# Expert outputs added into a DRAM table by the scatter, in place of a combine at the end

### What is the reference?

```python
    x = x + y @ wo.T                                   # attention
    flat = _rmsnorm(x, ln2_w).reshape(-1, Cx)
    probs = jax.nn.softmax(flat @ router_w.T, axis=-1)
    tp, ti = jax.lax.top_k(probs, TOPK)                # TOPK = 2 of NE = 8
    tp = tp / (jnp.sum(tp, axis=-1, keepdims=True) + 1e-09)
    weights = jnp.sum(tp[..., None] * jax.nn.one_hot(ti, NE, dtype=flat.dtype), axis=1)
    out = jnp.zeros_like(flat)
    for e in range(NE):
        hh = jax.nn.silu(flat @ w1[e].T) * (flat @ w3[e].T)
        out = out + weights[:, e:e + 1] * (hh @ w2[e].T)
    return x + out.reshape(Bx, Tx, Cx)
```

### What was edited?

The target of the scatter becomes a DRAM table with one row for each token and 512 rows more for rows that only fill up a block. SyncE stores x to it during the `at_` stage, group by group. The scatter adds to it, so a token's two rows land in the same place; a block's scatters wait for those of the block before. The gates travel with the rows, and ScalarE multiplies by them as it copies from PSUM. VectorE makes the row numbers of each block. The loads, the combine and the stores behind the loop are gone; one DMA copies the table to the output. The last gate step now writes into the packed rows and the first send waits for it. The plan of the `at_` stage has other times.

```diff
+        sum_dram = nc.dram_tensor("sum3", [B * N + GRAPHS * 128, C], F32).ap()
+        sum_by_token = sum_dram[0:B * N, :].rearrange("(b n) c -> n b c", n=N)
...
-            [lambda i, g: dve_.tensor_tensor(gates3[:, :, graphs(i, g)], gsm[g][:, 9:11, 0:GRAPHS],
-                                             row3(g, 0, 12).unsqueeze(1).to_broadcast([128, 2, GRAPHS]), ALU.mult), []],
+            [lambda i, g: dve_.tensor_tensor(packed[g][:, :, :, C + 1], gsm[g][:, 9:11, 0:GRAPHS],
+                                             row3(g, 0, 12).unsqueeze(1).to_broadcast([128, 2, GRAPHS]), ALU.mult),
+             [("at_ids", 0)]],
...
-                if not first(i):
-                    act.wait_ge(sem["xnt_psum"], upto(PH_AT, i, g) - 2)
+                act.wait_ge(sem["xnt_psum"], upto(PH_AT, i, g) - 2)
...
-                pool.wait_ge(sem["at_ids"], nth_group(i, g, 1, 1))
+                pool.wait_ge(turn("gate_step", g), gate_at(ONE_N + TWO_N, AT_N, i, g, 17))
...
-                act_.activation(y_out[at[1] % 4], y_bank(at[1])[:, :], ACT.Copy).then_inc(sem["big_yc"], 1)
+                for q in range(GRAPHS):
+                    gate = rows_in[at[1]][:, q * ROW3 + C + 1:q * ROW3 + C + 2]
+                    ins = act_.activation(slot(y_out[at[1] % 4], q), slot(y_bank(at[1]), q), ACT.Copy, scale=gate)
+                ins.then_inc(sem["big_yc"], 1)
...
             def scatter(b):
                 pool.wait_ge(sem["big_yc"], b + 1)
-                if b >= 2:
-                    pool.wait_ge(turn("big_scat", b % 2), b // 2 * GRAPHS * 16)
+                pool.wait_ge(sem["big_where"], b + 1)
+                if b:
+                    pool.wait_ge(turn("big_scat", (b - 1) % 2), (b + 1) // 2 * GRAPHS * 16)
+                else:
+                    pool.wait_ge(sem["stored"], GROUPS * 16)
                 for q in range(GRAPHS):
-                    where = rows_in[b % STEP3][:, q * ROW3 + C:q * ROW3 + C + 1].bitcast(U32)
-                    pool.indirect_dma_start(y_dram, bass.IndirectOffsetOnAxis(ap=where, axis=0),
+                    where = where3[:, b % STEP3, q:q + 1]
+                    pool.indirect_dma_start(sum_dram, bass.IndirectOffsetOnAxis(ap=where, axis=0),
                                             y_out[b % 4][:, q * C:(q + 1) * C], None,
-                                            bounds_check=2 * REGION3 - 1, oob_is_err=False)\
+                                            compute_op=ALU.add)\
                         .then_inc(turn("big_scat", b % 2), 16)
...
+            def places(at):
+
+                dve.wait_ge(sem[f"big_rows{at[1] % 4}"], every(at, 4, 16))
+                if before(at, STEP3):
+                    dve.wait_ge(turn("big_scat", at[1] % 2), every(before(at, STEP3), 2, 16 * GRAPHS))
+                names = rows_in[at[1]].rearrange("p (q r) -> p q r", r=ROW3)[:, :, C].bitcast(U32)
+                dve_.tensor_tensor(where3[:, at[1], :], names, nowhere3[:, :], ALU.min).then_inc(sem["big_where"], 1)
...
                 multiply(at, 1)
+                places(at)
...
             multiply(LAST, 2)
-            combine(dve)
...
-        AT_EVERY = 21.98
+        AT_EVERY = 22.67
...
+            for n in range(GROUPS):
+                sp.wait_ge(sem["x_new"], x_phase_done(PH_AT) + n + 1)
+                sp.dma_start(sum_by_token[:, n * GRAPHS:(n + 1) * GRAPHS, :], x[:, n * GRAPHS:(n + 1) * GRAPHS, :])\
+                    .then_inc(sem["stored"], 16)
+            sp.wait_ge(sem["stored"], GROUPS * 16)
             for k in range(2):
                 sp.wait_ge(turn("big_scat", k), BLOCKS3 // 2 * GRAPHS * 16)
-            c = NG * GRAPHS
-            y_parts = y_dram.rearrange("(c b p) n -> c p b n", c=2, p=128)
...
+            sp.dma_start(out.rearrange("(k b) n c -> k (b n c)", k=16),
+                         sum_dram[0:B * N, :].rearrange("(k r) c -> k (r c)", k=16)).then_inc(sem["stored"], 16)
+            sp.wait_ge(sem["stored"], (GROUPS + 1) * 16)
```

More of the change, by code:

```diff
@@ L89 @@
 mha_av mha_raw mha_rt mha_inv mha_o ln_shift two_h1 two_r1 two_h2 two_r2 two_gb two_mul at_var at_root
[L90 to L96, removed]
+at_shift at_score at_max at_exp at_pt at_ptc at_inv at_raw at_bc at_rstdc at_ids big_where""".split()
+CONSTS = """bf rows folds a score ones count names mask mask_rest fill_zero fill wide_v down1_high down1_low packed""".split()
+TURNS = """ssm_taps ssm_decay ssm_seg ssm_m mha_adj gate_step expert_gated expert_y expert_sum at_scat at_idx big_scat""".split()
 def program(nc, x_in, adj_in, small_in, down1_in, big3_in, out):
@@ L171, in program @@
         raw1 = sb("raw1", [128, W])
-        gates3 = sb("gates3", [128, 2, B])
         count3 = sb("count3", [128, E3])
@@ L181, in program @@
         token3 = sb("token3", [128, 1])
+        where3 = sb("where3", [128, 8, GRAPHS], U32)
+        nowhere3 = sb("nowhere3", [128, GRAPHS], U32)
         hold = sb("hold", [128, 2 * NG])
@@ L187, in program @@
         rows_dram = nc.dram_tensor("rows3", [E3 * REGION3 + SLOTS3, ROW3], F32).ap()
-        y_dram = nc.dram_tensor("y3", [2 * REGION3, C], F32).ap()
+        sum_dram = nc.dram_tensor("sum3", [B * N + GRAPHS * 128, C], F32).ap()
+        sum_by_token = sum_dram[0:B * N, :].rearrange("(b n) c -> n b c", n=N)
         packed = [late[:, B * C // 2 + g * 2 * GRAPHS * ROW3:B * C // 2 + (g + 1) * 2 * GRAPHS * ROW3]
@@ L2220, in program @@
         TWO_EVERY = 9.39
-        AT_PLAN = ("stats:0.00 mom:2.80 pw:3.83 w:4.53 apply:6.06 sr:6.75 xnT:7.79 r0:8.11 xcp:9.51 rm0:12.34 "
[8 rows of a table removed]
-        AT_EVERY = 21.98
+        AT_PLAN = ("stats:0.00 pw:1.64 mom:2.44 w:3.76 sr:4.66 apply:7.66 xnT:8.56 r0:9.87 xcp:10.06 r1:10.42 "
[8 rows of a table added]
+        AT_EVERY = 22.67
         def way(text):
@@ L2441, in _ @@
             dve.wait_ge(sem["const"], const("count"))
+            for q in range(GRAPHS):
+                dve_.tensor_scalar(nowhere3[:, q:q + 1], token3[:, :], float(B * N + q * 128), None, ALU.add)
             dve_.tensor_scalar(start3[:, :], column3[:, 0:E3], float(REGION3), -1.0, ALU.mult, ALU.add)
@@ L2444, in _ @@
             dve_.tensor_scalar(names3[:, 0, :], column3[:, 0:B], 128.0, token3[:, 0:1], ALU.mult, ALU.add)
-            dve_.tensor_scalar(row[:, 0, 0:1], token3[:, 0:1], float(REGION3), None, ALU.add).then_inc(sem["const"], 1)
+            dve_.tensor_scalar(names3[:, 1, :], column3[:, 0:B], 128.0, token3[:, 0:1], ALU.mult, ALU.add)\
+                .then_inc(sem["const"], 1)
             dve.wait_ge(sem["const"], const("names"))
-            dve_.tensor_scalar(names3[:, 1, :], column3[:, 0:B], 128.0, row[:, 0, 0:1], ALU.mult, ALU.add)\
-                .then_inc(sem["const"], 1)
-            dve.wait_ge(sem["const"], const("names_all"))
             dve.sem_inc(sem["at_cnt"], 1)
```

### What did one profiled run look like?

One profiled execution on the slowest core, in us unless ns is written; L12 is line 12 of the kernel. 1 busy time (PEld: TensorE's weight loads), 2 busy tenths in 40 slices (PEclk: granted clock), 3 DMA queues, 4 the chain that ended last, 5 costly groups with the idle time before them and its releaser, 6 DMA issues.

```text
span 2778.6 us, 49206 instructions
## 1 busy us (share of the span) xinstructions
PE 2262.7 (81%) x15988; PEld 1727.1 (62%) x15988; DVE 1579.4 (57%) x6162; ACT 1144.9 (41%) x3116; POOL 861.7 (31%) x1068
## 2 busy tenths in 40 slices
PE   4767777767999799999999779998768888399990
PEld 4656665655667577777777665555645665288880
DVE  5755655565999743343333564444745666466665
ACT  2433333342999611111111244553537777134430
POOL 1112222222111033333333310000113776566661
PEclk8978988897999989898999998999979999699995
DMA  5092000001000000000000100000000000122216
GB/s 180 0 394 110 0 0 0 0 0 38 17 19 15 5 1 0 0 0 0 0 0 0 63 0 1 0 0 1 0 1 9 32 25 31 51 65 71 71 53 181
DMA packets 57563, 99.65 MB, mean 36 GB/s; under 512 B 6463, under 2 KB 41285, under 8 KB 57089
## 3 DMA queue, kind: packets, MB, share of 16 engines
q1 hardware_dynamic: 45056, 70.62, 7.3%
q0 software_dynamic: 12416, 27.89, 3.3%
HBM read 42.36 MB, written 58.20 MB: 36 GB/s over the span
## 4 chain that ended last, share of the span: by engine, by line
PE 59%; issue 14%; DVE 13%; POOL 6%; ACT 5%; DMA 3%; DVEq 1%; ACTq 0%; SPq 0%; POOLq 0%
PE ps L1103 13%; PE ps L1998 6%; PE ps L2007 4%; PE ps L1076 3%; PE ps L1069 2%; PE ps L363 2%; ACT A L867 2%; POOL big L667 2%; PE ps L430 2%; DVE A L596 2%; DVE xn L287 2%; DMA x<-x_dram 2%; DVE stats L249 1%; PE ps L796 1%; DVE x L408 1%
## 5 line engine op out<-in xcount | busy, mean ns | idle before, releaser
L272 POOL TENSOR_TENSOR vare<-moments,small 128x4 f32<-128x4 f32 x112 | 22.6, 202 | 788.6 <-DVE moments L267 788.6
L1181 POOL TENSOR_TENSOR B<-B 128x512 f32<-128x512 f32 (+2 forms) x192 | 158.4, 825 | 315.4 <-DVE B L1135 304.2
L326 ACT ACTIVATE xnt<-ps 128x512 f32<-128x512 f32 x80 | 47.8, 597 | 460.5 <-PE ps L317 460.5
L1103 PE MATMUL ps<-big_rounded,A_rounded 128*128 128x512 f32 x512 | 206.5, 403 | 0.0
L2074 POOL DMA_INDIRECT y<-late x160 | 158.6, 991 | 99.7 <-ACT late L2035 59.6
L1135 DVE TENSOR_TENSOR B<-ps,gsm 128x512 f32<-128x512 f32 x128 | 81.5, 685 | 174.8 <-PE ps L1103 174.8
L867 ACT ACTIVATE A<-A,row 128x128 f32<-128x128 f32 x512 | 161.0, 393 | 15.0 <-DVE row L925 13.6
L1103 PE MATMUL ps<-big_rounded,odd_and_o_rounded 128*128 128x512 f32 x512 | 163.1, 400 | 0.0
L1998 PE MATMUL ps<-B_rounded 128*114 128x512 f32 (+1 forms) x480 | 158.6, 412 | 3.2 <-DVE B_rounded L2147 1.6
L287 DVE TENSOR_SCALAR xn<-x,moments,rstd 128x128 f32 (+1 forms) x384 | 132.3, 409 | 43.4 <-POOL rstd L275 42.1
L2165 DVE TENSOR_TENSOR A<-ps,C 114x512 f32<-114x512 f32 (+1 forms) x120 | 82.6, 688 | 104.9 <-ACT C L2029 104.9
(11 more groups left out here) (406 smaller groups left out, 6119.3 us busy)
## 6 DMA issues: line engine op xcount, KB each, us to landing
rows<-late SPq DMA_DIRECT2D x1, 34056.0 KB, 87.8
A<-y SPq DMA_DIRECT2D x16, 512.0 KB, 6.2
big<-big_dram SPq DMA_DIRECT2D x1, 4264.0 KB, 12.8
C<-adj_dram SPq DMA_DIRECT2D x16, 256.0 KB, 2.8
out_dram<-x SPq DMA_DIRECT2D x8, 512.0 KB, 3.8
small<-small_dram SPq DMA_DIRECT2D x1, 4017.5 KB, 12.4
y<-late POOLq DMA_INDIRECT x160, 2.3
big<-down_dram SPq DMA_DIRECT2D x1, 2048.0 KB, 8.0
```

The costliest lines, as they stand in the source:

```text
L1103: ins = pe_.matmul(PS[g][(2, 0)[e % 2] + b][:, :], h, w[:, j * 2 * W + b * W:j * 2 * W + (b + 1) * W], start=j == 0 and n == 0, stop=j == ...
L1181: pool_.tensor_tensor(t[:, 0:half], t[:, 0:half], t[:, half:2 * half], ALU.add)\
```

### What were the times without the change?

| | before |
|---|---|
| median of 3 runs | 2785.17 us (2780.94 to 2786.39) |
| the profiled execution, its own time | 2780.41 us |
| its span in the profile | 2778.6 us |
| busy: TensorE, VectorE, ScalarE, GpSimd | 2262.7, 1579.4, 1144.9, 861.7 us |
| instructions | 49206 |
| DRAM read, written | 42.36 MB, 58.20 MB |
| issue of one scatter on GpSimd, of 160 | 985 ns median |

### Did it help?

Change in run time: +4.1%.

The changed kernel takes 2897.98 us (median of 4 runs, 2894.56 to 2901.08) against 2784.0 us before: ratio 1.041, 95% interval 1.0392 to 1.0428, slower by 114 us. The profiled execution's span is 2895.1 us (2778.6 before).

| stretch | before, us | after, us | difference |
|---|---|---|---|
| span's start to the first root of the `at_` stage | 2038.6 | 2043.1 | +4.5 |
| first root to the first gather of the expert loop | 373.4 | 421.0 | +47.6 |
| first gather to the issue of the last scatter | 309.3 | 411.8 | +102.5 |
| issue of the last scatter to the end | 57.3 | 19.2 | -38.1 |

The account below looks back on a forecast made before the run. TensorE was taken to set the expert loop's pace at 7.2 us a block, kept or some 4 us lost; 2785 - 38 (tail) + 6 (stage before) + 4 (loop) + 2 (last blocks end later) = 2759 us, range 2738 to 2805.

Parts of the forecast that it names:

- The tail: After the expert loop: one 4.19 MB copy, taken as 17 us, replaces 55.10 us of loading, combining and storing; -38 us.
- The landing: In the expert loop: an adding scatter must also read its target, so it lands in 3 to 3.5 us, not 2.3.
- The chain of the scatters: In the expert loop: four issues and a landing, 6.2 us with 2.3 to landing, against 7.2; loses nothing or some 4 us.
- The rival that the forecast named: In the expert loop: landings of 5 us, 8.9 us a block, 68 us more, about 2823 us; slower had chance 0.24.
- The stage before: The `at_` stage ahead of the expert loop: new order, 45.3 us planned per turn in place of 44.0; +6 us.
- The small additions: Four gated ScalarE copies, a small VectorE operation per block and sixteen stores of x have room beside TensorE: 0 us.

### Why was the prediction wrong?

Forecast were 2759 us and a faster kernel; measured were 2898 us, 114 us slower than before. The main cause is the adding scatter: with a scatter that only writes, and so leaves out the sum, all else in the changed kernel kept, it took 2799.5 us (one run), 98.5 us less. The second is the new order of the steps in the stage before: with the old order put back alone it took 2850.7 us, 47.3 us less. With both edits at once it took 2747.6 us, 36 us less than the kernel before.

- **The tail: right.** Replacing load, combine and store by one copy was put at -38 us. From the last scatter's issue to the end the traces show 57.3 us before and 19.2 after, -38.1; the copy took 15.84 us (17 forecast).
- **The landing: right in size.** An adding scatter was taken to land in 3 to 3.5 us and not 2.3, because it must also read its target; it was 3.3 us. The reason is not shown: the profile counts 38.17 MB of HBM reads with the adding scatter and with the writing one.
- **The chain of the scatters: the step that failed.** The forecast set four issues 1.31 us apart and one landing against TensorE's 7.2 us a block, and kept the issue of a plain scatter for the adding one. An adding scatter holds GpSimd for 1.56 us (0.97 for the plain one in the same kernel), so the issues stood 1.87 us apart; and between a landing and the next issue another 0.75 us passed, which the sum left out. Three steps of 1.87, 3.38 and 0.75 make 9.7 us a block, 2.5 more than TensorE's, and the loop took 102.5 us longer where 4 had been put. Issues 1.31 us apart with the same landing and gap would have made 8.1, an estimate from these figures: the landing and the gap would have set the pace without the slower issue too. Even with the wait for the block before gone, four issues and a gather make 8.76 us a block: with two tables that the blocks add to in turn (the odd blocks' part is left out of the output), GpSimd issued without a pause and the kernel still took 2853.2 us (one run). The rival that the forecast named, a chain of 8.9 us a block, was the right mechanism, and it put the whole excess on the landing.
- **The stage before: mis-sized.** It was put at +6 us, an estimate from the times written into its plan, which over eight turns make 11; it took 47.6 us longer. The plan only sets the order in which each engine runs its steps. Before, a group took 19.1 us, while the plan said 21.98, so its times were no durations. What counts is the order on GpSimd: the new one has it wait for one group's last gate step and issue two sends ahead of the root that starts the other group. TensorE then idles longer, and its granted clock in that stage was 0.86 and not 1.00. Of the 4.8 us by which a group grew, 2.7 are TensorE's instructions at the lower clock (busy for 75.74 us in four groups, 64.98 before) and 2.1 are idling. With that one send moved behind the root, the kernel took 2859.6 us (one run), 38 us less, and the clock was 0.98; one group in it that still ran at 0.85 took 22.98 us and the next, at 1.00, 20.75. The forecast had no term for the clock.
- **The small additions: right.** The gated copies and the row numbers were put at nothing beside TensorE; with a writing scatter the loop took 310.3 us against 309.3, and that holds the wait and the padding rows, which the forecast did not name, as well. The sixteen stores of x cost the stage nothing either: 373.2 us against 373.4 with the old order.

The page "DMA: Bandwidth & Descriptors" of the Trainium skill says in its section "SWDGE vs HWDGE vs iDMA" that accumulating per element is a feature of DMAs issued from GpSimd alone. Here all 160 stood on GpSimd's queue; no run tried another engine. Its section "Rules for kernel authors" says that an accumulating DMA reads its target and writes it later with nothing held in between, so that one must wait for the earlier DMA's semaphore. Every run here that adds waits for the block that last added to the same table, so none shows a lost sum; the wait for the block directly before cost 44.7 us, by the run with two tables in turn.

### What carries over to other kernels?

When a kind of DMA changes, price its issue on the engine that issues it as well as its landing, and add up that engine's whole work for one round of the loop; here GpSimd had 6.5 us of work in a round of 7.2 (four scatters and a gather, 1.3 us each with the pause behind them) and got 8.8. A wait for one's own last transfer puts landing and issues in one chain, so a sum over it has to hold every link, the time from landing to the next issue too. A step that waits belongs behind the steps that start the next round on its engine: moving one send behind a root gave 38 us back, and a good part of that was TensorE's clock: look at the granted clock of the stage as well as at the waits.

### What did the runs show of the hardware?

- Adding in the scatter costs in three ways, shown by two kernels that differ in this alone: 1.56 us of GpSimd for 128 rows of 512 bytes against 0.97, 3.3 us to landing against 2.2, and 112 more packets per scatter.
- A DRAM-to-DRAM copy of 4.19 MB in sixteen contiguous rows took 15.84 us from its issue to the end, 265 GB/s.
- The same two matmuls of 512 columns took 1.12 us where the granted clock was 1.00 (2.4 GHz) and 2.08 us where it was 0.50 (1.2 GHz). It was 0.50 where TensorE had idled 1.36 us, worked 0.65 us and idled 1.62 us again; it was 1.00 behind a single gap of 1.39 us (the send moved) and behind gaps of 0.38 and 0.69 us (the old order). The last gap alone does not decide: early in the stage with the old order the pair took 2.07 us, also behind 0.69 us. No run varied the idling by itself.
- Within one kernel a group at the lower clock took 2.2 us longer than the next: 22.98 us at a mean of 0.85 and 20.75 us at 1.00 for the same 198 instructions of TensorE.
